# A vision tower on one core: attention in groups of three batches, its scaled maximum made on GpSimd, without filler instructions

## The chip, the cores and the metric

One core of a Trainium2 chip runs one program. The time is the device time of one execution in microseconds (us). The engines run beside one another: TensorE (PE), VectorE (DVE), ScalarE (ACT), GpSimd (POOL) and SyncE (SP, which only issues DMAs). Each takes its own instructions in order and waits on semaphores that others raise.

## The reference

Sixteen images become tokens (38 per image, 256 wide) and pass through two layers. What the change touches is the attention of the second layer, which for each of the 16 batches and 16 heads is

```
q, k, v = tokens @ Wq.T, @ Wk.T, @ Wv.T          # 38 x 256 per batch, heads of 16 columns
s       = q @ k.T                                 # per head, 38 x 38; scaled by 1/4 in the softmax
keep    = s is among the 19 largest of its row, and s / 4 >= the clipped threshold
p       = exp((s - rowmax) / 4) * keep
out     = (p / sum(p)) @ v                        # then @ Wo.T + bo
```

After it come an output projection, a layer normalisation and a mixture of 16 experts.

## The kernel before

The tokens lie in 5 tiles of 128 rows, row number token * 16 + batch. Before the attention a projection makes `qT` and `kT` (columns in the order of batches). Another, `project_v`, makes `v`, which ScalarE copies to `g_tok`; SyncE writes it to `v_dram`, from which `load_v` fetches one batch at a time: 38 rows of 1 KB.

The attention handles one batch at a time. A batch's 16 heads x 38 query rows are 608 rows, held as 5 tiles of 128 partitions. Its steps and engines are:

- POOL `mask_q` (L1755): spreads q over the heads into `qm`. It runs two batches ahead.
- PE `scores` (L788): six products in fp32, two passes each, so 12 matmul instructions with 128 stationary columns and 38 moving ones.
- ACT `copy_scores` (L1113): scores from PSUM to `scS`.
- DVE `topk`: `keep_mask` of the batch before (L1497), then three rounds of `max` (L1520, L1530, L1540) with two rounds of `match_replace` between them (L1525, L1535; each is a value load and a replace), then the threshold `cthr` (L1543). Each round has five instructions, and waits for the round before by `done(c)`. Four small instructions lie between the rounds: the scaled maximum `nb` (L1523), the row sums of the batch before (`sum_probs`, L1502), their reciprocals (`invert_sums`, L1506), and a `memset` of a spare cell (`plain`, L1494).
- ACT `exps` (L1120): five exponentials with `nb` as the bias.
- POOL `mask_p` (L1763): exponential times keep mask; `norm_p` (L1767): times the reciprocal sum.
- PE `turn_probs` (L798): five transposes of a 128 x 38 tile; ACT `copy_probs` (L1132).
- PE `values` (L807): 16 heads, two passes each, 38 stationary columns and 16 moving ones; ACT `copy_o` (L1139).
- PE `turn_out` (L814): two transposes; ACT `copy_oT` (L1147, two instructions) into `xnT`.

TensorE's order is written out: at step k it runs `scores(k)`, `turn_probs(k-2)`, `values(k-3)`, `turn_out(k-4)`. The other engines run two batches per turn of a loop, with the first ones peeled off. When `copy_oT` of the last batch is done, PE begins the output projection (L833, L834).

Of the kernel before, what the change touches and what calls it, by code (L numbers as in the profile page):

```python
# [41 lines left out]
ROW = HG * NV * CW  # L42

# [48 lines left out]
def pipeline_rings(eng, stages, more):  # L92
# [9 lines left out]
    for k in range(max(lag for _, lag in stages)):  # L102
        for fn, lag in stages:
            if k < lag:
                fn(more * RING + (NE + k - lag), (k - lag) % RING)

# [10 lines left out]
def build(nc, a, out):  # L117
    with ExitStack() as ctx:
# [117 lines left out]
        nb, cthr, rinv = sb("nb", [P, 2, 5]), sb("cthr", [P, 2, 5]), sb("rinv", [P, 2, 5])  # L236
# [39 lines left out]
        def value_done(j):  # L276
# [17 lines left out]
        v_loaded = [sem("v_loaded0"), sem("v_loaded1")]  # L294
        qm_zero, qm_ready, sc_mm, sc_ready, nb_ready, keep_ready, exp_ready, pm_ready, rinv_ready, pn_ready = [
            sem(n) for n in ("qm_zero", "qm_ready", "sc_mm", "sc_ready", "nb_ready", "keep_ready", "exp_ready",
                             "pm_ready", "rinv_ready", "pn_ready")]
        top_step, sum_ready = sem("top_step"), sem("sum_ready")
# [75 lines left out]
        def _(sp):  # L374
# [89 lines left out]
            sp.wait_ge(f2_mm, NT)  # L464
            for e in range(EARLY, RING):
                load_w(e, e)
# [6 lines left out]
            def load_v(n, s):  # L473

                if past(n, 2):
                    sp.wait_ge(pv_mm, n - 1)
                sp.dma_start(vS[0:T, s], v_img[n]).then_inc(v_loaded[s], 16)

            pipeline(sp, [(load_v, 0)], B, 2, 2)


# [29 lines left out]
        def _(pe):  # L511
# [269 lines left out]
            def scores(n, s):  # L781
# [11 lines left out]
            def turn_probs(n, s):  # L793
                pe.wait_ge(pn_ready, n + 1)
                if past(n, 2):
                    pe.wait_ge(pt_ready, n - 1)
                for tile in range(5):
                    ins = nc.tensor.transpose(ps(2 + 2 * s, tile * P, (tile + 1) * P, T), pm[:, s, tile], ident[:])  # L798
                ins.then_inc(pt_mm, 1)

            def values(n, s):
                pe.wait_ge(pt_ready, n + 1)
                pe.wait_ge(v_loaded[s], (n - s) * 8 + 16)
                if past(n, 2):
# [110 lines left out]
        def _(act):  # L915
# [192 lines left out]
            def copy_scores(n, s):  # L1108
                act.wait_ge(sc_mm, n + 1)
                if past(n, 2):  # L1110
# [4 lines left out]
            def exps(n, s):  # L1115
                act.wait_ge(nb_ready, n + 1)
                if past(n, 2):
# [5 lines left out]
                if isinstance(n, int) and n == 0:  # L1123
# [3 lines left out]

            def copy_probs(n, s):
                act.wait_ge(pt_mm, n + 1)
                if past(n, 2):  # L1130
                    act.wait_ge(pv_mm, n - 1)
                fn(ptS[0:T, s, 0:NTOK], psum[0:T, (2 + 2 * s) * 512:(2 + 2 * s) * 512 + NTOK], ACT.Copy)\  # L1132
                    .then_inc(pt_ready, 1)

            def copy_o(n, s):
                act.wait_ge(pv_mm, n + 1)
                if past(n, 2):
                    act.wait_ge(ot_mm, n - 1)
                fn(oS[0:T, s], ps(6 + s, 0, D, T), ACT.Copy).then_inc(pv_ready, 1)  # L1139

            def copy_oT(n, s):
                act.wait_ge(ot_mm, n + 1)

                for k in range(KD):
                    flat = xnT[:].rearrange("p k n -> p (k n)")
                    dst = flat[:, bass.DynSlice(n + (B + k * (B + NP)), T, step=B)]
                    ins = fn(dst, ps(6 + s, 256 + k * T, 256 + (k + 1) * T), ACT.Copy)  # L1147
                ins.then_inc(ot_ready, 1)

            pipeline(act, [(copy_scores, 0), (exps, 0), (copy_probs, 2), (copy_o, 3), (copy_oT, 4)], B, 2, 4)  # L1150


# [724 lines left out]
```

## Time and profile before

| what | value |
|---|---|
| median of the runs | 569.85 us (569.54, 569.85, 575.38) |
| the profiled execution's own time | 571.98 us |
| its span in the trace | 570.2 us |
| PE busy | 502.1 us (88%) |
| DVE busy | 324.3 us (57%) |
| POOL busy | 183.3 us (32%) |
| ACT busy | 147.2 us (26%) |

The 1.8 us between the profiled execution's time and its span lie around the span. Shares are means over a program of many stages with different limits; the attention is one stage of them, and its own stretch of the span is what to read. PE's matmuls are pipelined, so PE can count as busy while its clock is at half: the granted clock stands in a column of its own (1.00 is 2.4 GHz, 0.50 is 1.2 GHz).

### The profile page before, as it was taken

The numbers are of one execution on the slowest core, as the hardware profiler recorded it, in microseconds if no ns is written. First come the engines' busy times: TensorE is split into PE (matmuls) and PEld (weight loads), VectorE is DVE, ScalarE is ACT, GpSimd is POOL, SyncE is SP. The second block draws the span as 40 slices with busy tenths as digits, with TensorE's granted clock in tenths as the row PEclk, the third lists the DMA queues.
The fourth block names the chain that finished last, engine by engine and source line by source line (L and its number), as shares of the span: only waits on it lengthen the run. The fifth ranks groups of instructions, "written<-read, shape, count | busy, mean of one in ns | idle before, by whom it ended". The sixth has DMA issues, their size and how long they took to land. (4 is left out here: it accounts for less than half of the span.)

```text
span 570.2 us, 8436 instructions
## 1 busy us (share of the span) xinstructions
PE 502.1 (88%) x2718; PEld 362.6 (64%) x2718; DVE 324.3 (57%) x1216; ACT 147.2 (26%) x402; POOL 183.3 (32%) x206
## 2 busy tenths in 40 slices
PE   3973888989899967899978799999998999999996
PEld 2752345546455554446836689898755659898885
DVE  0368899999999888472833867776332321101012
ACT  1123122232212132343024344434311311112110
POOL 0106575767788671000311434333110030000003
PEclk9977799999999985799978555555555799999999
DMA  8913720304030019300093000000000020079933
GB/s 256 391 45 72 226 72 1 112 1 129 1 115 19 10 25 331 111 2 0 1 358 130 10 7 7 7 9 7 7 0 0 1 70 20 28 252 312 310 118 101
DMA packets 36888, 52.34 MB, mean 92 GB/s; under 512 B 9441, under 2 KB 30379, under 8 KB 35860
## 3 DMA queue, kind: packets, MB, share of 16 engines
q1 hardware_dynamic: 36372, 50.55, 27.1%
q0 software_dynamic: 480, 1.31, 0.8%
q8 instruction: 22, 0.36, 0.3%
q14 instruction: 14, 0.11, 0.1%
HBM read 44.05 MB, written 9.90 MB: 95 GB/s over the span
## 5 line engine op out<-in xcount | busy, mean ns | idle before, releaser
L517 PE MATMUL psum<-r 128*128 128x80 f32 (+2 forms) x432 | 69.8, 319 | 0.7 <-ACT r L1092 0.7
L1719 POOL TENSOR_TENSOR sr<-r 128x512 f32<-128x512 f32 x38 | 48.8, 1284 | 44.0 <-DVE r L1357 44.0
L517 PEld LDWEIGHTS psum<-r 128*128 128x128 f32 (+1 forms) x432 | 57.0, 182 | 8.1 <-ACT r L1092 1.1
L640 PE MATMUL psum<-r,ident 128*128 128x512 f32 x76 | 43.1, 650 | 11.7 <-POOL r L1707 11.6
L1616 DVE TENSOR_TENSOR r<-r,psum 128x320 f32<-128x320 f32 x16 | 7.8, 487 | 78.4 <-ACT r L1184 78.4
L644 PE MATMUL psum<-r,ident 128*128 128x512 f32 x76 | 42.4, 641 | 10.5 <-DVE r L1344 9.9
L788 PE MATMUL psum<-r 128*128 128x38 f32 x192 | 40.5, 389 | 6.1 <-POOL r L1755 5.3
L655 PEld LDWEIGHTS psum<-sr,ident 128*128 128x128 f32 x320 | 40.1, 191 | 8.9 <-issue 7.4
L788 PEld LDWEIGHTS psum<-r 128*128 128x128 f32 x192 | 38.4, 303 | 8.0 <-POOL r L1755 6.2
L655 PE MATMUL psum<-sr,ident 128*128 128x128 f32 (+1 forms) x320 | 42.1, 277 | 0.5 <-POOL sr L1719 0.5
L1707 POOL TENSOR_TENSOR r<-r 128x512 f32<-128x512 f32 x38 | 40.1, 1058 | 0.0
L807 PEld LDWEIGHTS psum<-r 38*38 38x38 f32 x512 | 35.2, 178 | 6.7 <-issue 6.7
L807 PE MATMUL psum<-r 38*38 38x16 f32 x512 | 36.9, 224 | 0.5 <-ACT xnT L1147 0.5
L1639 POOL TENSOR_TENSOR rstd<-ve,neghalf 128x1 f32<-128x1 f32 x20 | 12.6, 632 | 74.8 <-DVE ve L1241 60.3
L640 PEld LDWEIGHTS psum<-r,ident 128*128 128x128 f32 x76 | 12.4, 195 | 37.5 <-POOL r L1707 22.9
L1798 POOL TENSOR_TENSOR cell<-neghalf 128x1 f32<-128x1 f32 x1 | 0.2, 194 | 95.2 <-DMA ys_dram<-r 95.2
L1357 DVE TENSOR_TENSOR r<-r,psum 128x512 f32<-128x512 f32 x38 | 25.9, 683 | 7.1 <-PE psum L644 6.4
L1763 POOL TENSOR_TENSOR r<-r 128x190 f32<-128x190 f32 x16 | 9.4, 586 | 56.1 <-issue 20.9
L1341 DVE TENSOR_TENSOR r<-r,psum 128x512 f32<-128x512 f32 x38 | 26.1, 687 | 2.1 <-ACT psum L996 0.2
L1350 DVE TENSOR_TENSOR r<-sa,psum 128x512 f32<-128x512 f32 x38 | 26.1, 686 | 1.3
L1344 DVE TENSOR_TENSOR r<-r,psum 128x512 f32<-128x512 f32 x38 | 25.8, 679 | 0.0
L1347 DVE TENSOR_REDUCE sa<-r 128x32 f32<-128x512 f32 x38 | 25.8, 678 | 0.0
(244 smaller groups left out, 900.9 us busy)
## 6 DMA issues: line engine op xcount, KB each, us to landing
r<-in_gate_up SPq DMA_DIRECT2D x8, 1024.0 KB, 5.2
r<-in_down SPq DMA_DIRECT2D x12, 512.0 KB, 6.7
packed_dram<-r SPq DMA_DIRECT2D x4, 768.0 KB, 3.2
r<-packed_dram SPq DMA_DIRECT2D x3, 768.0 KB, 5.0
xs_dram<-in_zero SPq DMA_DIRECT2D x16, 128.0 KB, 2.6
w1t<-in_gate_up SPq DMA_DIRECT2D x2, 1024.0 KB, 5.4
sr<-in_down SPq DMA_DIRECT2D x4, 512.0 KB, 7.4
w2t<-in_gate_up SPq DMA_DIRECT2D x2, 1024.0 KB, 7.2
```

What stands on the lines that cost most here:

```text
L517: ins = mm(dst, lhs(k), rhs(k), start=(k == 0), stop=(k == chunks - 1))
L640: mm(ps(x_bank(t), 0, ST), ident[:], kv[t % 2], start=True, stop=False)
L644: mm(ps(x_bank(t), 0, ST), ident[:], decayed[t % 2], start=False, stop=True).then_inc(x_mm, 1)
L655: ins = mm(ps(0, 0, steps * CW), ident[:], src[:, jj, 0:steps * CW], start=(jj == 0), stop=(jj == HD - 1))
L788: ins = mm(ps(s, tile * T, (tile + 1) * T), qm[:, s, at:at + P], kT[:, half * B * T + n * T:half * B * T + (n + 1) * T], start=(i == 0), s ...
L807: ins = mm(ps(6 + s, hh * HD, (hh + 1) * HD, T), ptS[0:T, s, hh * T:(hh + 1) * T], vS[0:T, s, hh * HD:(hh + 1) * HD], start=True, stop=True)
L1341: v.tensor_tensor(s4(prod), s4(before), along_i(awb(t, PA)), ALU.mult).then_inc(scan_step, 1)
L1344: v.tensor_tensor(s4(decayed[t % 2]), s4(before), along_i(awb(t, PW)), ALU.mult)\
L1350: v.tensor_tensor(s4(outer), along_j(sa[:].rearrange("p (h i) -> p h i", h=2)), along_i(awb(t, PB)), ALU.mult).then_inc(scan_step, 1)
L1357: v.tensor_tensor(after, outer, ps(x_bank(t), 0, ST), ALU.add).then_inc(s_ready, 1)
L1707: g.tensor_tensor(s4(kv[t % 2]), along_j(tcol(t, PV)), along_i(tcol(t, PK)), ALU.mult)\
L1719: g.tensor_tensor(dst, s4(state[t % 2]), along_i(tcol(t, PR)), ALU.mult).then_inc(sr_ready, 1)
```

## The change

Batches are grouped: batch 0 alone, then five groups of three (`GB` = 3, `NG` = 6; `members(g)` lists a group's batches). `scores`, `topk`, `exps` and `mask_q` still run for each batch. What is new:

- `mask_p` writes its batch into a third of `pm`'s columns, so that one `turn_probs(g)` transposes five tiles of 128 x 114.
- The probabilities are no longer divided before the product with `v` (`norm_p`, `sum_probs` and `invert_sums` are gone). `vS` gets a 17th column of ones per head, and is block diagonal over the three batches (blocks of zeros and the ones come from a new input, `vblank`, loaded once). `values(g)` has the same 16 heads and two passes, with 38 stationary columns over 114 rows and 51 moving columns; the 17th column of each block is the row sum.
- `divide(g)` on DVE, after `topk` of every third batch, takes the reciprocals of the sums in PSUM and multiplies (two instructions) from PSUM into `oS`. ACT's `copy_o` is gone.
- `turn_out(g)` makes six transposes, `copy_oT(g)` two copies of 114 columns.
- `nb` is made by POOL (`shift`, one batch ahead of `mask_p`), and DVE's `plain` remains only ahead of batch 0.
- `v` is loaded in runs of 64 bytes (16 heads x 38 rows per batch), three DMAs per group, once `values` of the group before is done; `vblank` is loaded ahead of the weights of experts 4 to 7.
- All loops over batches are written out, and TensorE's order is `turn_probs(g)`, `scores(3g+3)`, `values(g)`, `scores(3g+4)`, `scores(3g+5)`, `turn_out(g)`.

The core of the diff:

```diff
+GB = 3
+NG = 1 + (B - 1) // GB
...
-        ex, keep, pm = carve(r2, 4540, 2, 5, T), carve(r2, 4920, 2, 5, T), carve(r2, 5300, 2, 5, T)
-        ptS = carve(r2, 5680, 2, NP)
-        vS, oS = carve(r2, 6960, 2, D), carve(r2, 7472, 2, D)
-        mx = carve(r2, 7984, 2, 5, 24)
-        scS = carve(r2, 8224, 2, 5, T)
+        ex, keep = carve(r2, 4540, 2, 5, T), carve(r2, 4920, 2, 5, T)
+        pm = carve(r2, 5300, 2, 5, GB * T)
+        ptS = carve(r2, 6440, 2, NTOK)
+        vS = carve(r2, 7656, GB, NH, HD + 1)
+        oS = carve(r2, 8472, GB, D)
+        mx = carve(r2, 9240, 2, 5, 24)
+        scS = carve(r2, 9480, 2, 5, T)
...
+            sp.dma_start(vS[0:GB * T], a["vblank"].rearrange("p (b h c) -> p b h c", b=GB, h=NH)).then_inc(v_blank, 16)
...
+            for g in range(NG):
+                if g >= 1:
+                    sp.wait_ge(pv_mm, g)
+                for b, n in enumerate(members(g)):
+                    sp.dma_start(vS[b * T:(b + 1) * T, b, :, 0:HD], v_img[n].rearrange("t (h c) -> t h c", h=NH))\
+                      .then_inc(v_loaded, 16)
...
-            def turn_probs(n, s):
-                pe.wait_ge(pn_ready, n + 1)
-                if past(n, 2):
-                    pe.wait_ge(pt_ready, n - 1)
+            def turn_probs(g):
+                w = len(members(g)) * T
+                pe.wait_ge(pm_ready, GB * g + 1)
+                if g >= 2:
+                    pe.wait_ge(ot_ready, g - 1)
                 for tile in range(5):
-                    ins = nc.tensor.transpose(ps(2 + 2 * s, tile * P, (tile + 1) * P, T), pm[:, s, tile], ident[:])
+                    ins = nc.tensor.transpose(ps(2 + 2 * (g % 2), tile * P, (tile + 1) * P, w),
+                                              pm[:, g % 2, tile, 0:w], ident[:])
                 ins.then_inc(pt_mm, 1)
-            def values(n, s):
-                pe.wait_ge(pt_ready, n + 1)
-                pe.wait_ge(v_loaded[s], (n - s) * 8 + 16)
-                if past(n, 2):
-                    pe.wait_ge(ot_ready, n - 1)
+            def values(g):
+                m = len(members(g))
+                pe.wait_ge(pt_ready, g + 1)
+                pe.wait_ge(v_loaded, 16 * (GB * g + 1))
+                if g >= 1:
+                    pe.wait_ge(pv_ready, g)
                 for hh in range(NH):
-                    ins = mm(ps(6 + s, hh * HD, (hh + 1) * HD, T), ptS[0:T, s, hh * T:(hh + 1) * T],
-                             vS[0:T, s, hh * HD:(hh + 1) * HD], start=True, stop=True)
+                    at = (hh % 8) * m * (HD + 1)
+                    ins = mm(ps(6 + hh // 8, at, at + m * (HD + 1), T), ptS[0:m * T, g % 2, hh * T:(hh + 1) * T],
+                             vS[0:m * T, 0:m, hh], start=True, stop=True)
                 ins.then_inc(pv_mm, 1)
-            def turn_out(n, s):
-                pe.wait_ge(pv_ready, n + 1)
+            def turn_out(g):
+                m = len(members(g))
+                pe.wait_ge(pv_ready, g + 1)
                 for k in range(KD):
-                    ins = nc.tensor.transpose(ps(6 + s, 256 + k * T, 256 + (k + 1) * T),
-                                              oS[0:T, s, k * P:(k + 1) * P], ident[0:T, 0:T])
+                    for b in range(m):
+                        at = P + (k * m + b) * T
+                        ins = nc.tensor.transpose(ps(3 + 2 * (g % 2), at, at + T),
+                                                  oS[0:T, b, k * P:(k + 1) * P], ident[0:T, 0:T])
                 ins.then_inc(ot_mm, 1)
-            for k in range(B + 4):
-                for fn, lag in ((scores, 0), (turn_probs, 2), (values, 3), (turn_out, 4)):
-                    if 0 <= k - lag < B:
-                        fn(k - lag, (k - lag) % 2)
-                if k == 1:
-                    project_v()
-            pe.wait_ge(ot_ready, B)
+            scores(0)
+            scores(1)
+            project_v()
+            scores(2)
+            for g in range(NG):
+                turn_probs(g)
+                scores(GB * g + 3)
+                values(g)
+                scores(GB * g + 4)
+                scores(GB * g + 5)
+                turn_out(g)
...
+            def copy_probs(g):
+                act.wait_ge(pt_mm, g + 1)
+                if g >= 2:
+                    act.wait_ge(pv_mm, g - 1)
+                w = len(members(g)) * T
+                fn(ptS[0:w, g % 2], psum[0:w, (2 + 2 * (g % 2)) * 512:(2 + 2 * (g % 2)) * 512 + NTOK], ACT.Copy)\
+                    .then_inc(pt_ready, 1)
+            def copy_oT(g):
+                act.wait_ge(ot_mm, g + 1)
+                m, first = len(members(g)), members(g)[0]
+                for k in range(KD):
+                    at = P + k * m * T
+                    ins = fn(xnT[:, k, B:B + NTOK].rearrange("p (t b) -> p t b", b=B)[:, :, first:first + m],
+                             ps(3 + 2 * (g % 2), at, at + m * T).rearrange("p (b t) -> p t b", b=m), ACT.Copy)
+                ins.then_inc(ot_ready, 1)
+            for n in range(B):
+                copy_scores(n)
+                if n % GB == 2:
+                    if n >= GB:
+                        copy_oT(n // GB - 1)
+                    copy_probs(n // GB)
+                exps(n)
+                if n == 0:
                     for j in range(NT):
                         act.wait_ge(v_mm, j + 1)
                         fn(g_tok[:, j], ps(6 + j % 2, 0, D), ACT.Copy).then_inc(v_ready, 1)
+            copy_oT(NG - 2)
+            copy_probs(NG - 1)
+            copy_oT(NG - 1)
...
-            def keep_mask(n, s):
+            def keep_mask(n):
+                s = n % 2
+                if n >= 2:
+                    dve.wait_ge(pm_ready, n - 1)
                 v.tensor_tensor(keep[:, s], scS[:, s], cthr[:, s].unsqueeze(2).broadcast_to([P, 5, T]), ALU.is_ge)\
                     .then_inc(keep_ready, 1)
-            def sum_probs(n, s):
-                dve.wait_ge(pm_ready, n + 1)
-                v.tensor_reduce(rinv[:, s], pm[:, s], X, ALU.add).then_inc(sum_ready, 1)
-            def invert_sums(n, s):
-                dve.wait_ge(sum_ready, n + 1)
-                v.reciprocal(rinv[:, s], rinv[:, s]).then_inc(rinv_ready, 1)
-            def topk(n, s):
+            def divide(g):
+                m, first = len(members(g)), members(g)[0]
+                dve.wait_ge(pv_mm, g + 1)
+                if g >= 1:
+                    dve.wait_ge(ot_mm, g)
+                o = psum[0:T, 6 * 512:8 * 512].rearrange("p (a x) -> p a x", a=2)[:, :, 0:8 * m * (HD + 1)]
+                o = o.rearrange("p a (x c) -> p a x c", c=HD + 1)
+                v.reciprocal(rinv[0:T, :, 0:8 * m], o[:, :, :, HD]).then_inc(rinv_ready, 1)
+                dve.wait_ge(rinv_ready, g + 1)
+                for u in range(2):
+                    ins = v.tensor_tensor(
+                        oS[0:T, 0:m, u * P:(u + 1) * P].rearrange("p b (h c) -> p h b c", h=8),
+                        o[:, u, :, 0:HD].rearrange("p (h b) c -> p h b c", h=8),
+                        rinv[0:T, u, 0:8 * m].rearrange("p (h b) -> p h b", h=8).unsqueeze(3)
+                        .broadcast_to([T, 8, m, HD]), ALU.mult)
+                ins.then_inc(pv_ready, 1)
+            def topk(n):
+                s = n % 2
                 sc = [scS[:, s, i] for i in range(5)]
                 done = lambda c: dve.wait_ge(top_step, n * 6 + c)
                 dve.wait_ge(sc_ready, n + 1)
-                if past(n, 1):
-                    done(0)
-                    keep_mask(n - 1, 1 - s)
-                else:
-                    plain()
+                done(0)
+                keep_mask(n - 1) if n else plain()
                 for i in range(5):
                     ins = v.max(mx[:, s, i, 0:8], sc[i])
                 ins.then_inc(top_step, 1)
                 done(1)
-                v.tensor_scalar(nb[:, s], mx[:, s, :, 0], -0.25, None, ALU.mult).then_inc(nb_ready, 1)
                 for i in range(5):
                     ins = v.match_replace(without8[:, i], mx[:, s, i, 0:8], sc[i], NEG)
                 ins.then_inc(top_step, 1)
                 done(2)
-                sum_probs(n - 1, 1 - s) if past(n, 1) else plain()
                 for i in range(5):
                     ins = v.max(mx[:, s, i, 8:16], without8[:, i])
                 ins.then_inc(top_step, 1)
                 done(3)
-                invert_sums(n - 1, 1 - s) if past(n, 1) else plain()
                 for i in range(5):
                     ins = v.match_replace(without16[:, i], mx[:, s, i, 8:16], without8[:, i], NEG)
                 ins.then_inc(top_step, 1)
                 done(4)
-                plain()
                 for i in range(5):
                     ins = v.max(mx[:, s, i, 16:24], without16[:, i])
                 ins.then_inc(top_step, 1)
                 done(5)
                 v.tensor_tensor(cthr[:, s], mx[:, s, :, KEEP - 1], thr5[:], ALU.max).then_inc(top_step, 1)
-            pipeline(dve, [(topk, 0)], B, 2, 2)
+            for n in range(B):
+                topk(n)
+                if n % GB == 0 and n:
+                    divide(n // GB - 1)
             dve.wait_ge(top_step, 6 * B)
-            keep_mask(B - 1, 1)
-            sum_probs(B - 1, 1)
-            invert_sums(B - 1, 1)
+            keep_mask(B - 1)
+            divide(NG - 1)
...
+            def mask_p(n):
+                s = n % 2
+                group, b = group_of(n)
                 pool.wait_ge(exp_ready, n + 1)
                 pool.wait_ge(keep_ready, n + 1)
-                if past(n, 2):
-                    pool.wait_ge(pt_mm, n - 1)
-                g.tensor_tensor(pm[:, s], ex[:, s], keep[:, s], ALU.mult).then_inc(pm_ready, 1)
-            def norm_p(n, s):
-                pool.wait_ge(rinv_ready, n + 1)
-                g.tensor_tensor(pm[:, s], pm[:, s], rinv[:, s].unsqueeze(2).broadcast_to([P, 5, T]), ALU.mult)\
-                    .then_inc(pn_ready, 1)
-            def probs(n, s):
-                mask_p(n, s)
-                if not isinstance(n, int) or n + 2 < B:
-                    mask_q(n + 2, s)
-                norm_p(n, s)
-            mask_q(0, 0)
-            mask_q(1, 1)
-            pipeline(pool, [(probs, 0)], B - 2, 2, 2)
-            probs(B - 2, 0)
-            probs(B - 1, 1)
+                if group >= 2:
+                    pool.wait_ge(pt_mm, group - 1)
+                g.tensor_tensor(pm[:, group % 2, :, b * T:(b + 1) * T], ex[:, s], keep[:, s], ALU.mult)\
+                    .then_inc(pm_ready, 1)
+            def shift(n):
+                s = n % 2
+                pool.wait_ge(top_step, 6 * n + 1)
+                if n >= 2:
+                    pool.wait_ge(exp_ready, n - 1)
+                g.tensor_scalar(nb[:, s], mx[:, s, :, 0], -0.25, None, ALU.mult).then_inc(nb_ready, 1)
+            mask_q(0)
+            mask_q(1)
+            shift(0)
+            for n in range(B):
+                mask_q(n + 2)
+                if n + 1 < B:
+                    shift(n + 1)
+                mask_p(n)
```

## Rows read from the trace of the kernel before

**Rows 1.** Busy time by stretch: us, PE, PEld, DVE, ACT, POOL, PEclk, DMA share, GB/s

```profile
319.30:398.00 78.70, 78.65 (x622) 70.49 (x623) 56.86 (x516) 32.70 (x120) 27.68 (x37) 0.50 0.02 7
414.20:430.00 15.80, 15.80 (x31) 8.39 (x31) 5.70 (x19) 1.42 (x2) 2.50 (x4) 0.50 0.00 0
```

**Rows 2.** Chain that ended last, attention: start us, us, engine, tile, line

```profile
350.93 2.71 PE psum L788 x12
353.64 1.07 PE psum L798 x5
354.71 2.24 PE psum L807 x32
356.94 0.36 PE psum L814 x2
...
414.17 2.08 PE psum L833 x4
```

**Rows 3.** Waits in the stretch 319.3 to 398

```profile
ACT r L1113 <- PE psum L788: 28.1, 12, 2.4
DVE r L1497 <- ACT r L1113: 18.7, 12, 1.7
```

**Rows 4.** Timeline of DVE, one batch: start us, us, line, operation, output and input

```profile
312.20 0.36 DVE L1497 TENSOR_TENSOR r<-r,cthr 128x190 f32<-128x190 f32 x1 [3.47 <-ACT r L1113]
312.47 0.59 DVE L1520 MAX8 r<-r 128x8 f32<-128x38 f32 x5
313.09 0.21 DVE L1523 TENSOR_SCALAR nb<-r 128x5 f32<-128x5 f32 x1
313.22 0.08 DVE L1525 MATCH_VALUE_LOAD r<-r 128x8 f32 x1
...
314.17 0.35 DVE L1502 TENSOR_REDUCE rinv<-r 128x5 f32<-128x190 f32 x1
314.44 0.58 DVE L1530 MAX8 r<-r 128x8 f32<-128x38 f32 x5
315.06 0.19 DVE L1506 RECIPROCAL rinv<-rinv 128x5 f32<-128x5 f32 x1
315.17 0.05 DVE L1535 MATCH_VALUE_LOAD r<-r 128x8 f32 x1
...
316.10 0.20 DVE L1540 MAX8 r<-r 128x8 f32<-128x38 f32 x1
316.12 0.06 DVE L1494 MEMSET cell<- 128x1 f32 x1
316.21 0.48 DVE L1540 MAX8 r<-r 128x8 f32<-128x38 f32 x4
316.73 0.16 DVE L1543 TENSOR_TENSOR cthr<-r,thr 128x5 f32<-128x5 f32 x1
317.04 0.36 DVE L1497 TENSOR_TENSOR r<-r,cthr 128x190 f32<-128x190 f32 x1 [0.15 <-DVE cthr L1543]
```

**Rows 5.** A DVE product that reads PSUM, by line: ns minimum/median/maximum

```profile
L1616 DVE TENSOR_TENSOR r<-r,psum x16: 486/487/489, 472.2 to 553.2; 128x320 f32<-128x320 f32 x16
```

**Rows 6.** Groups by line and form, POOL: busy us, mean ns, idle before

```profile
L1763 POOL TENSOR_TENSOR r<-r 128x190 f32<-128x190 f32 x16 | 9.4, 586 | 56.1 <-issue 20.9 <-PE psum L798 18.5 <-DVE r L1497 16.8
L1798 POOL TENSOR_TENSOR cell<-neghalf 128x1 f32<-128x1 f32 x1 | 0.2, 194 | 95.2 <-DMA ys_dram<-r 95.2
```

**Rows 7.** SP's line L434, the scan's output: five DMAs in runs of 128 bytes

```profile
DMA to landing us min/median/max: 2.0/2.5/5.3
```

**Rows 8.** Timeline of the stage's end, DVE and ACT

```profile
403.47 0.36 DVE L1497 TENSOR_TENSOR r<-r,cthr 128x190 f32<-128x190 f32 x1
403.72 0.67 ACT L1132 ACTIVATE r<-psum 38x608 f32<-38x608 f32 x1 [1.34 <-PE psum L798]
```

**Rows 9.** Timeline around the copies of v, SP and ACT

```profile
307.25 5.05 SPq L469 DMA_DIRECT2D v_dram<-g_tok  x5
...
311.84 0.32 ACT L1113 ACTIVATE r<-psum 128x190 f32<-128x190 f32 x1
```

More of the change, by code:

```diff
@@ L105, in pipeline_rings, with group_of, members @@
                 fn(more * RING + (NE + k - lag), (k - lag) % RING)
+def group_of(n):
+    return (n + GB - 1) // GB, (n - 1) % GB if n else 0
+def members(g):
+    return range(GB * g - GB + 1, GB * g + 1) if g else range(1)
 def scan_groups(j, group):
@@ L235, in build @@
         fst = sb("fst", [P, NT, 6])
-        nb, cthr, rinv = sb("nb", [P, 2, 5]), sb("cthr", [P, 2, 5]), sb("rinv", [P, 2, 5])
+        nb, cthr, rinv = sb("nb", [P, 2, 5]), sb("cthr", [P, 2, 5]), sb("rinv", [P, 2, 8 * GB])
         lg, oh, rt1 = sb("lg", [P, NT, NE]), sb("oh", [P, NT, NE]), sb("rt1", [P, NT, NE])
@@ L779, in project_v, with scores @@
                           lambda k: wat[:, 2, k], KD).then_inc(v_mm, 1)
-            def scores(n, s):
+            def scores(n):
+                if n >= B:
+                    return
+                s = n % 2
                 pe.wait_ge(qm_ready, n + 1)
-                if past(n, 2):
+                if n >= 2:
                     pe.wait_ge(sc_ready, n - 1)
@@ L828, in _ @@
+            pe.wait_ge(ot_ready, NG)
             for j in range(NT):
@@ L1113, in copy_scores, with exps @@
                 fn(scS[:, s].rearrange("p i k -> p (i k)"), ps(s, 0, 5 * T), ACT.Copy).then_inc(sc_ready, 1)
-            def exps(n, s):
+            def exps(n):
+                s = n % 2
                 act.wait_ge(nb_ready, n + 1)
-                if past(n, 2):
+                if n >= 2:
                     act.wait_ge(pm_ready, n - 1)
@@ L1126, in exps @@
                         fn(g_tok[:, j], ps(6 + j % 2, 0, D), ACT.Copy).then_inc(v_ready, 1)
[L1128 to L1150, printed above, removed]
+            copy_oT(NG - 2)
+            copy_probs(NG - 1)
+            copy_oT(NG - 1)
             load_table(ACT.Sigmoid)
@@ L1747, in _, with mask_q @@
             mask = cst[:, C_HM:C_HM + HG].unsqueeze(1).unsqueeze(3).broadcast_to([P, KD, HG, T])
-            def mask_q(n, s):
-                if past(n, 2):
+            def mask_q(n):
+                if n >= B:
+                    return
+                s = n % 2
+                if n >= 2:
                     pool.wait_ge(sc_mm, n - 1)
-                src = qT[:, :, bass.ds(n * T, T)].unsqueeze(2).broadcast_to([P, KD, HG, T])
+                src = qT[:, :, n * T:(n + 1) * T].unsqueeze(2).broadcast_to([P, KD, HG, T])
                 dst = qm[:, s].rearrange("p (k n) -> p k n", k=KD)[:, :, 0:HG * T]
@@ L1756, in mask_q @@
                     .then_inc(qm_ready, 1)
-            def mask_p(n, s):
+            def mask_p(n):
+                s = n % 2
+                group, b = group_of(n)
                 pool.wait_ge(exp_ready, n + 1)
                 pool.wait_ge(keep_ready, n + 1)
-                if past(n, 2):
-                    pool.wait_ge(pt_mm, n - 1)
-                g.tensor_tensor(pm[:, s], ex[:, s], keep[:, s], ALU.mult).then_inc(pm_ready, 1)
-            def norm_p(n, s):
-                pool.wait_ge(rinv_ready, n + 1)
-                g.tensor_tensor(pm[:, s], pm[:, s], rinv[:, s].unsqueeze(2).broadcast_to([P, 5, T]), ALU.mult)\
-                    .then_inc(pn_ready, 1)
-            def probs(n, s):
-                mask_p(n, s)
-                if not isinstance(n, int) or n + 2 < B:
-                    mask_q(n + 2, s)
-                norm_p(n, s)
-            mask_q(0, 0)
-            mask_q(1, 1)
-            pipeline(pool, [(probs, 0)], B - 2, 2, 2)
-            probs(B - 2, 0)
-            probs(B - 1, 1)
+                if group >= 2:
[3 more added lines that the diff above has]
+            def shift(n):
+                s = n % 2
+                pool.wait_ge(top_step, 6 * n + 1)
+                if n >= 2:
+                    pool.wait_ge(exp_ready, n - 1)
[8 more added lines that the diff above has]
+                mask_p(n)
             for j in range(NT):
@@ L1836 @@
     cst[:, C_HM:C_HM + HG] = np.arange(P)[:, None] // HD == np.arange(HG)
+    vblank = np.zeros((GB, T, GB, NH, HD + 1), np.float32)
+    for b in range(GB):
+        vblank[b, :, b, :, HD] = 1
     arrays = {
@@ L1848 @@
         "tri": np.triu(np.ones((P, P), np.float32), 1),
-        "cst": cst,
+        "cst": cst, "vblank": vblank.reshape(GB * T, -1),
         "zero": np.zeros((P, D), np.float32),
```

20 lines of the change are left out of this document (8 added, 12 removed).

## The prediction, made before the changed kernel ran

> **What bounds the kernel now.** I looked first for the stretch that the change touches. The attention runs from the first scores at about 302.5 us to the output projection, whose first product starts at 414.17 [rows 2]. In its steady part, 319.3 to 398.0, PE is busy 78.65 of 78.70 us, at a granted clock of 0.50 (1.2 GHz, half of the full clock), while DVE is busy 56.86, ACT 32.70 and POOL 27.68 [rows 1]. The chain of waits names PE too: from batch to batch it goes through scores 2.71, transposes 1.07, values 2.24 and turned outputs 0.36, in sum 6.38 us, and through nothing else [rows 2]. The waits confirm it from the other side: ACT waits for PE's scores 28.1 us, and DVE waits for ACT's copy of them 18.7 us, in 12 waits [rows 3]. So PE is the bound and DVE is next, with 1.56 us to spare per batch. What the change takes from PE counts only until DVE is late, and then DVE's own work per batch sets the pace. That is the number to work out with care.
>
> **PE after the change.** The scores stay: three batches, 3 x 2.71 = 8.13 us per group. A group of three now has one set of five transposes instead of three. Each still moves 128 columns, with 114 stationary ones in place of 38; I take 1.25 us where a set took 1.07. The 32 passes of the values are run once per group. A pass took 2.24 / 32 = 0.070 us with 38 stationary and 16 moving columns; the new one has 38 and 51. The nearest rows at this clock are that one (the floor, 0.070) and the transposes, which have 38 and 128 and take 1.07 / 5 = 0.214 [rows 2]. If the moving columns alone set a long pass, 51 of them take 51 / 128 x 0.214 = 0.085; on a straight line between the two rows they take 0.115. I take 0.09, so 2.9 us per group (ends 2.2 and 3.7). Six turned outputs at 0.18 make 1.1. The sum is 8.13 + 1.25 + 2.9 + 1.1 = 13.4 us per group, where three batches took 19.1.
>
> **DVE after the change.** One batch that waits for nobody shows the cost: from `keep_mask` at 312.20 to the next at 317.04, 4.84 us [rows 4]. Out of it go `nb`, from 313.09 to the next start at 313.22 (0.13); the row sums, 314.17 to 314.44 (0.27); and the reciprocals, 315.06 to 315.17 (0.11). The `memset` gives nothing: the maxima around it start 0.11 apart (316.10, 316.21), as five in 0.59 do elsewhere, and it ran inside at 316.12. That leaves 4.84 - 0.51 = 4.33; I take 4.35. What the trace does not show is a `max` or `match_replace` that itself follows the wait for the round before, since until now a small instruction always stood between. An instruction that follows such a wait starts 0.03 us after the end of the one awaited (312.47 + 0.59, then 313.09). `keep_mask`, which has two waits, started 0.15 after `cthr`'s end (316.73 + 0.16, then 317.04). So each of four waits costs between nothing more and 0.12 more; I take nothing, and keep 4 x 0.12 x 15 = 7.2 us for the upper end. A gain from it is excluded, since the round before must end either way. `keep_mask` gets a third wait, long fulfilled; with the same 0.1 it is 1.6 us at the upper end, nothing at the lower.
>
> `divide` comes once per group. Its reciprocals have 48 elements: with 0.19 for five [rows 4] and about a nanosecond per further element (a product of 190 elements takes 0.36 [rows 4], one of 320 takes 0.487 [rows 5]), 0.24, and 0.03 for the wait. Its two products have 384 elements out of PSUM each: 0.487 + 64 x 0.001 = 0.55, of which the next instruction overlaps the last 0.08 or so, as the maxima's start shows that instructions overlap (`keep_mask` lasts 0.36 and the first maximum starts after 0.27 [rows 4]). So 0.27 + 2 x 0.47 = 1.2. While it runs, `cthr` is awaited anyway, which saves 0.2. Net 1.0 per group. So DVE takes 3 x 4.35 + 1.0 = 14.05 us per group, over PE's 13.4: **DVE becomes the bound**, by a small margin.
>
> **Is DVE ever kept waiting?** I followed a group with zero at the start of `topk(3g+1)`. `keep_mask` and the first maxima end at 0.9. POOL's `shift` is not in the trace; its ends are 0.19 and 0.59, POOL's sum of one column and its product of 190, and I take 0.3, as its five columns are nearest to the one [rows 6]. `mask_p` stands behind `shift` on POOL's queue and takes 0.59, so it ends at 1.9, 0.7 later than it did; behind it stand the next `mask_q` and, on PE, `turn_probs`, `scores(3g+3)` and all else. Those run to 3.15 and 5.9; `values` to 8.8; the two further scores to 11.5 and 14.3; `turn_out`, which awaits `divide` at 14.05, to 15.4. The next `turn_probs` may start at 14.05 + 1.9 = 16.0, so PE keeps 0.6 us in hand. Scores are needed, copied, at 8.7, 14.05 and 18.4, and are there by 6.9 (behind `exps` of the batch before), 11.9 and 17.0. `exps` is later by what `shift` is; that lies behind the rest of `topk`, with 1.4 us to spare, and costs 1:1 beyond that. `copy_o` leaves ACT and no one misses it. On SP the `vblank` load (114 rows x 816 x 4 bytes = 0.37 MB) goes ahead of the weights of four experts (6.3 MB by their shapes), which is 6% more to move before the `v` stores; these come only at 307.25, when `v` is there [rows 9].
>
> **Start, end and sum.** `topk(1)` still starts at 312.20, since ACT copies `v` before the scores of batch 1, which end at 312.16 [rows 9]. From there: 15 batches x 4.35 = 65.2, and four divides of 1.0 on the way, to 381.4. Then the tail, one after another: the fifth divide 1.0, `keep_mask` 0.46 with its wait, `mask_p` 0.7, `turn_probs` 1.35, `copy_probs` 0.7 (0.67 now [rows 8]), values with their issue 3.3, the last divide 1.4, `turn_out` 1.3, `copy_oT` 0.8: 11.0. The projection starts at 392.4 instead of 414.17, 21.7 us sooner. (Before, it took 10.7 from the last `keep_mask` at 403.47 [rows 8] to the projection.) Nothing behind it awaits a load that is not long there, so it carries to the end: 571.98 - 21.7 = 550.3 for the profiled execution. That one lay 2.1 above the median of the runs, 569.85, so I give **548.5**.
>
> **A rule against it.** The `v` loads are now 608 runs of 64 bytes per batch. The nearest row is the output of the scan, up to 1024 runs of 128 bytes, which landed in 2.0 to 5.3 us [rows 7]; per run that is at most 5.2 ns, so 608 take 2.0 to 3.2, and three in a row at most 9.5. From the end of `values(g)` at 8.8 to the next at 14.05 + 5.9 there are 11.1 us, and 4.2 more before `divide` would stand still. So the sum has nothing for it. The Trainium skill, "DMA: Bandwidth & Descriptors", Specifications, asks for at least 512 bytes per transfer and says that below that the DMA engine does a read-modify-write. If each run so cost what 512 bytes cost, a load would be like one of 0.31 MB, an estimate from that page. It is why the second rival below has a chance at all.
>
> **The rivals.** (1) *The waits without a small instruction ahead of them are dear*: up to 7.2 + 1.6 us as above, and the time is 553 to 557. For it speaks the gap of 0.15 at `keep_mask`; against it, all gaps of 0.03. (2) *Slower: the v loads*. They decide from 15.3 us per group on, and every further microsecond comes five times, since DVE stands at `divide` with `topk` behind it. For a loss of 1% they would have to eat 21.7 + 5.7 = 27.4 us, 5.5 per group, so 20.8 per group or 11.4 ns per run, over twice the slowest row: 575 or more. (3) *PE stays the bound*: if the 51-column pass cost as much as the dearest pass of the stage, 2.71 / 12 = 0.226, values take 7.2, PE's group 17.7, and five groups cost 18 us more: 567. The transposes with more columns on the moving side speak against it. (4) *The clock comes back*: with a full clock in the tail and in the projection (15.8 us at 0.50 [rows 1]) some 2.7 + 7.9 us more are gained: 538. Against it: PE was busy throughout that projection and its clock did not rise.
>
> **How the numbers follow.** Forecast as worked out, 544 to 553: 0.68. Rival 1: 0.15. Rival 2: 0.04. Rival 3: 0.05. Rival 4: 0.08. The range 540 to 558 holds the forecast, the first rival with all its bounds, and a clock that comes back late in the projection; what is left out is about 0.17. A measurement of this kernel tells about 1% (5.7 us) from no change: under 564.1 lie the forecast, rivals 1 and 4, and a small part of rival 3, 0.92; within 1% most of rival 3, 0.05; slower 0.03.
>
> **What would show it.** In the changed trace DVE should have no idle time between `topk(1)` and the last divide, 4.35 us from `keep_mask` to `keep_mask`, and 1.0 more in every third batch. PE should be idle a few per cent of the stage, ahead of `turn_probs`, with the clock at 0.50, and passes of values near 0.09 us. The projection should start near 392.4. It is wrong if `max` or `match_replace` starts more than 0.05 after the round before, if DVE waits at `divide` for `values`, or if the last copy comes well before or after 392.

## The result and the profile after

| | before | after |
|---|---|---|
| median of the runs | 572.62 us (569.54 to 577.21, 4 runs) | 547.32 us (545.59 to 548.76, 4 runs) |
| ratio, 95% interval | | 0.955 (0.947 to 0.964) |
| profiled execution: span | 570.2 us | 544.4 us |
| start of the execution to the first scores | 302.6 us | 299.4 us |
| first scores to the first product of the output projection ("the stretch") | 111.6 us | 89.3 us |
| from there to the end | 156.0 us | 155.7 us |

The forecast was 548.5, within 540 to 558. The median before is now one of four runs, one more than ahead of the prediction. Of the 25.8 us between the two spans, 22.3 lie in the stretch, 3.1 ahead of it and 0.4 behind. The 3.1 have nothing to do with the change: in the projections of the first layer TensorE's granted clock came up for good some 10 us sooner in this execution (at 227.3 instead of 237.6), and in four later executions of ungrouped kernels, whose code up to there is the same, the first scores came at 297.6 to 298.9, sooner still. The rows are for the same two slices of either kernel (us, PE, PEld, DVE, ACT, POOL, PEclk, DMA share, GB/s). First the kernel before:

```profile
220.00:230.00 10.00, 7.48 (x20) 4.92 (x19) 6.75 (x24) 2.64 (x5) 2.52 (x4) 0.50 1.05 391
230.00:245.00 15.00, 12.96 (x53) 7.15 (x52) 7.47 (x12) 6.85 (x14) 0.65 (x1) 0.86 0.15 54
```

and the changed one:

```profile
220.00:230.00 10.00, 6.96 (x22) 4.46 (x21) 7.63 (x26) 3.34 (x8) 2.51 (x4) 0.64 1.05 392
230.00:245.00 15.00, 13.27 (x58) 7.62 (x59) 9.41 (x11) 8.32 (x16) 0.65 (x1) 1.00 0.17 58
...
319.30:378.00 58.70, 49.40 (x300) 46.05 (x300) 55.66 (x479) 21.96 (x89) 22.47 (x36) 0.50 0.09 10
388.70:404.50 15.80, 15.77 (x30) 8.36 (x31) 5.70 (x19) 1.49 (x2) 2.52 (x4) 0.50 0.00 0
```

The last two answer to [rows 1]. PE was busy 78.65 of 78.70; now it is 49.40 of 58.70, and DVE 55.66. The clock is 0.50 as before, and the output projection takes 15.8 us, as it did. The timeline of DVE shows the new pace (it answers to [rows 4]); the threshold of batch 5 and the start of batch 6 stand first, the threshold of batch 6 and the division behind them:

```profile
331.03 0.17 DVE L1583 TENSOR_TENSOR cthr<-r,thr 128x5 f32<-128x5 f32 x1
331.29 0.36 DVE L1534 TENSOR_TENSOR r<-r,cthr 128x190 f32<-128x190 f32 x1
331.56 0.59 DVE L1564 MAX8 r<-r 128x8 f32<-128x38 f32 x5
332.19 0.09 DVE L1568 MATCH_VALUE_LOAD r<-r 128x8 f32 x1
...
335.37 0.17 DVE L1583 TENSOR_TENSOR cthr<-r,thr 128x5 f32<-128x5 f32 x1
335.45 0.45 DVE L1544 RECIPROCAL rinv<-psum 38x48 f32<-38x48 f32 x1
335.93 1.01 DVE L1547 TENSOR_TENSOR r<-psum,rinv 38x384 f32<-38x384 f32 x2
336.87 0.34 DVE L1534 TENSOR_TENSOR r<-r,cthr 128x190 f32<-128x190 f32 x1
```

From `cthr` to `cthr` 4.34 us, and no line has idle time noted. The value load starts 0.04 after the maxima (331.56 + 0.59, then 332.19), with nothing ahead of it. `cthr` (335.37) to the next `keep_mask` is 0.26 without a division (331.03 to 331.29) and 1.50 with one (335.37 to 336.87), so a division costs 1.24 net. PE's timeline over one group, from its transposes (L816) to the next:

```profile
338.64 1.32 PE L816 MATMUL psum<-ident,r 128*114 128x128 f32 x5 [0.78 <-POOL r L1810]
339.81 2.78 PE L805 MATMUL psum<-r 128*128 128x38 f32 x12
342.52 2.94 PE L828 MATMUL psum<-r 114*38 114x51 f32 x32
345.39 2.78 PE L805 MATMUL psum<-r 128*128 128x38 f32 x12
348.50 2.78 PE L805 MATMUL psum<-r 128*128 128x38 f32 x12 [0.33 <-POOL r L1800]
351.25 0.86 PE L838 MATMUL psum<-ident,r 38*128 38x38 f32 x6
352.89 0.46 PE L816 MATMUL psum<-ident,r 128*114 128x128 f32 x1 [0.78 <-POOL r L1810]
```

A group takes 14.25 us. PE waits 0.78 ahead of the transposes and 0.33 for a spread q, so 13.1 are its own. The chain of waits, where one might look for the bound, is misleading here:

```profile
356.40 0.13 POOL nb L1818
356.53 0.07 issue
356.60 0.59 POOL r L1810
357.18 1.17 POOL r L1800
358.35 2.34 issue
```

It names POOL and a nameless 2.34 us per batch. Those are DVE's rounds that wait on one another: POOL's next step awaits DVE's maxima, and from `topk(1)` to the last division but one DVE has no wait that the timeline notes. Here the engine without idle time is the bound, not the one that the chain names: work added to it lengthens every batch (`nb_on_vector` below).

### The profile page after: what moved, and what is told of

It reads as the page before. It is cut to its first block and busy times, and to the rows that moved or that the text cites. A ratio compares the mean times of both kernels' runs of the same rounds, so it can differ in the third digit from the quotient of the medians.

```text
span 544.4 us, 7302 instructions
## 1 busy us (share of the span) xinstructions
PE 467.1 (86%) x2348; PEld 335.8 (62%) x2348; DVE 324.0 (60%) x1168; ACT 132.6 (24%) x356; POOL 178.3 (33%) x206
## 5 line engine op out<-in xcount | busy, mean ns | idle before, releaser
L1150 ACT ACTIVATE r<-r,nb 128x38 f32<-128x38 f32 x80 | 19.1, 314 | 41.1 <-POOL nb L1818 41.1
L1381 DVE TENSOR_REDUCE sa<-r 128x32 f32<-128x512 f32 x38 | 25.8, 679 | 0.0
L569 PE MATMUL psum<-r 128*128 128x256 f32 x60 | 15.8, 418 | 9.1 <-DMA r<-in_tok_cls 9.1
L1800 POOL TENSOR_TENSOR r<-r,cst 128x608 f32<-128x608 f32 x16 | 19.3, 1212 | 9.4 <-issue 9.4
```

The costliest lines, as they stand in the source:

```text
L1800: g.tensor_tensor(dst.rearrange("p k (h q) -> p k h q", h=HG), src, mask, ALU.mult)\
```

## The experiments

A column holds what the profile of each kernel shows: the stretch as above, its part from the second batch's `keep_mask` on ("from batch 1": the time before that depends on TensorE's clock during the projection of v and was 9.6 us where its mean over that time was 0.82 and 11.3 where it was 0.70, in kernels with the same start), and the pace from `keep_mask` to `keep_mask`. Where the pace has two values, the larger holds the division of a group of three. Each ratio is to runs of the kernel before that were made beside that kernel (medians 569.9 to 570.6 for the experiments).

| kernel | median, us | ratio to before (95%) | stretch | from batch 1 | pace, us |
|---|---|---|---|---|---|
| before | 572.62 | | 111.6 | 102.0 | 6.37 (mean) |
| after | 547.32 | 0.955 (0.947 to 0.964) | 89.3 | 79.7 | 4.34, 5.58 |
| nb_on_vector | 549.02 | 0.959 (0.953 to 0.965) | 92.6 | 81.3 | 4.45, 5.69 |
| fillers_back | 547.32 | 0.957 (0.951 to 0.963) | 91.1 | 79.8 | 4.35, 5.60 |
| before_vector_only | 570.53 | 1.000 (0.996 to 1.003) | 113.9 | 102.6 | 6.37 |
| values_twice | 550.50 | 0.966 (0.958 to 0.974) | 94.0 | 82.8 | 4.34, 5.59 |
| transposes_thrice | 549.69 (one) | | 93.1 | 81.8 | 4.34, 5.59 |
| before_half_values | 560.17 | 0.984 (0.982 to 0.987) | 102.8 | 91.5 | 5.68 (mean) |
| half_values_mask_q_first | 552.31 | 0.968 (0.963 to 0.973) | 95.1 | 85.4 | 5.30 (mean) |
| mask_q_late | 569.50 | 1.000 (0.997 to 1.003) | 112.4 | 101.1 | 6.14 |
| before_mask_q_first | 568.44 | 0.997 (0.994 to 1.001) | 112.1 | 100.8 | 6.37 (mean) |
| v_loads_twice | 568.90 | 0.997 (0.994 to 1.000) | 110.8 | 101.2 | 4.35, 8.99 |
| tail_order | 550.20 | 0.965 (0.959 to 0.970) | 90.1 | 78.8 | 4.34, 5.58 |
| early_and_tail | 543.67 | 0.954 (0.951 to 0.956) | 85.3 | 79.1 | 4.34, 5.59 |

**nb_on_vector.** In `topk`, after `done(1)`; on POOL, `shift` is gone:

```diff
+                v.tensor_scalar(nb[:, s], mx[:, s, :, 0], -0.25, None, ALU.mult).then_inc(nb_ready, 1)
-                if n + 1 < B:
-                    shift(n + 1)
```

> The grouped kernel, with the scaled maximum made on VectorE again and the GpSimd step gone. Its stretch from the first scores to the first product of the output projection took 89.3 us (111.6 before the change). Theory A (VectorE sets the pace of the grouped kernel, and every instruction of its that starts between two rounds counts in full): 0.13 us more per batch over 15 batches, so 91.2 us, and 4.47 us from one keep mask to the next instead of 4.34. Theory B (the chain over GpSimd sets it: masked probabilities behind the scaled maximum): the exponentials and the masked probabilities come earlier, and the stretch gets shorter by 2 us or more. Within a run's own spread, total times differ by about 2 us in either case.

The pace is 4.45, 0.11 more, and the part from batch 1 is 1.6 us longer. A holds, with 0.11 for 0.13; B, a gain, does not. (The stretch came out 92.6 instead of 91.2 because the time before batch 1 was 11.3 us here.)

**fillers_back.** After each of `done(1)` to `done(4)`:

```diff
+                plain()
```

> The grouped kernel, with a memset of one spare cell on VectorE ahead of each of the four rounds that follow a wait. Theory A (such a memset runs inside the start of the next round): stretch 89.3 us, plus at most 1, and 4.34 us per batch. Theory B (each takes its own 0.06 us or more): 60 of them, 3.6 to 6 us more, 4.6 us or more per batch. Theory C (the wait is cheaper behind a small instruction): less than 4.3 us per batch.

A holds: 0.01 us per batch, so the memsets neither cost nor help.

**before_vector_only.** In the ungrouped kernel, `nb` by POOL's `shift(n + 1)` ahead of `mask_p(n)`, no `plain` behind `done(4)`, and the loops written out:

```diff
-            pipeline(dve, [(topk, 0)], B, 2, 2)
+            for n in range(B):
+                topk(n, n % 2)
```

> The kernel before, one batch at a time, with only VectorE relieved: scaled maximum on GpSimd, no memsets, all loops over batches written out as in the changed kernel. Theory A (TensorE sets the pace without groups): stretch 111.6 us within 1, 6.37 us per batch. Theory B (the gain came from VectorE's shorter batch or from the loops): 0.13 to 0.5 us less per batch over 15 batches, so 104 to 110 us.

The pace is 6.37 still. What was taken from DVE is worth nothing without the groups.

**mask_q_late.** The grouped kernel with POOL's queue in its old order:

```diff
             for n in range(B):
-                mask_q(n + 2)
                 if n + 1 < B:
                     shift(n + 1)
                 mask_p(n)
+                mask_q(n + 2)
```

> The grouped kernel, with one step of GpSimd's queue put back where it was before the change: the spreading of q for batch n + 2 behind the masked probabilities of batch n instead of ahead of the scaled maximum of batch n + 1. No instruction is added or taken away. Theory A (the changed kernel gains only because this step is off the loop scores, copy, maxima, scaled maximum, masked probabilities, spread q, scores): from a batch's start its spread q for the next is ready 0.3 + 0.6 + 0.35 + 0.6 + 1.2 = 3.0 us later, scores at half clock 2.7 and the copy 0.4 follow, so about 6.1 us per batch instead of 4.34, and a stretch of 108 to 114 us: nearly the whole gain is gone. Theory B (grouping alone makes the gain, the order on GpSimd is free): stretch 89 to 91 us.

A holds: 569.5 us, the whole gain is gone, with the same instructions. One turn of the loop in its timeline:

```profile
345.81 0.24 POOL L1818 TENSOR_SCALAR nb<-r 128x5 f32<-128x5 f32 x1 [4.18 <-DVE r L1564]
346.01 0.59 POOL L1810 TENSOR_TENSOR r<-r 128x190 f32<-128x190 f32 x1
346.55 1.21 POOL L1800 TENSOR_TENSOR r<-r,cst 128x608 f32<-128x608 f32 x1
...
347.82 2.78 PE L805 MATMUL psum<-r 128*128 128x38 f32 x12 [3.36 <-POOL r L1800]
...
350.64 0.33 ACT L1142 ACTIVATE r<-psum 128x190 f32<-128x190 f32 x1 [3.36 <-PE psum L805]
351.00 0.36 DVE L1534 TENSOR_TENSOR r<-r,cthr 128x190 f32<-128x190 f32 x1 [1.89 <-ACT r L1142]
...
351.95 0.24 POOL L1818 TENSOR_SCALAR nb<-r 128x5 f32<-128x5 f32 x1 [4.18 <-DVE r L1564]
```

Scaled maximum, masked probabilities, spread q, scores, copy, keep mask and maxima, scaled maximum: 6.14 us, each waiting for the one before, while PE and DVE both idle.

**before_mask_q_first.** The other half of the question, in the ungrouped kernel:

```diff
             def probs(n, s):
+                if not isinstance(n, int) or n + 2 < B:
+                    mask_q(n + 2, s)
                 mask_p(n, s)
-                if not isinstance(n, int) or n + 2 < B:
-                    mask_q(n + 2, s)
```

> The kernel before, one batch at a time and whole, with one step of GpSimd's queue moved: the spreading of q for batch n + 2 ahead of the masked probabilities of batch n. It is the fourth case beside the kernel before (neither grouped nor this order), the changed kernel (both) and the grouped kernel with the old order (569.5 us, no gain left). Theory A (TensorE's 6.37 us per batch bound the kernel before, and the loop of 5.7 to 6.1 us through this step lies just below, so both must go): 6.37 us per batch, no change of the total within 0.5%. Theory B (the order alone makes the gain): 4.8 to 5.3 us per batch, a total of 550 to 555 us.

A holds. Its stretch from 330 to 390 us shows why:

```profile
330.00:390.00 60.00, 60.00 (x486) 53.24 (x486) 43.84 (x384) 25.14 (x94) 20.93 (x28) 0.50 0.02 7
```

PE is busy all 60 us. Neither the groups nor this order alone gains; both together take 22 us off the stretch. The step of POOL's queue is a change by itself, which the title does not name.

**before_half_values** makes the ungrouped kernel's products for 8 of 16 heads (half of the output left out), and **half_values_mask_q_first** the same with the edit of `before_mask_q_first`:

```diff
-                for hh in range(NH):
+                for hh in range(NH // 2):
```

> The kernel before, with the products of probabilities and v made for 8 of the 16 heads only (the other half of the output is left out): 1.12 us less of TensorE's time per batch. Theory A (TensorE sets the pace without groups, and VectorE's 4.84 us per batch are next): 6.37 - 1.12 = 5.25 us per batch, over some 14 batches 15 to 17 us less, stretch 95 to 97 us. Theory B (it is a chain of waits across engines rather than TensorE's own time): less than half of that.

> The kernel before, one batch at a time, with 8 of the 16 heads' products of probabilities and v (half of the output left out), and with the spreading of q for batch n + 2 ahead of the masked probabilities of batch n on GpSimd's queue. With the half products alone the pace was 5.69 us per batch. Theory A (that pace is the loop of scores, copy, keep mask, masked probabilities, spread q; TensorE's own 5.25 lies just below): 5.25 to 5.3 us per batch, stretch 6 us less than with the half products alone, counted from the second batch's keep mask. Theory B (something else holds it): 5.69 again.

Of 1.12 us taken from PE per batch only 0.69 came out, and PE was busy 56.93 of 60 us (330 to 390). Both theories for the first run missed it: at 5.68 another loop was next, above PE's own 5.25. The chain of `before_half_values` names it, from scores (L788) over their copy, the keep mask, the masked probabilities (L1763) and the spread q (L1755) to the next scores:

```profile
350.65 2.79 PE psum L788 x12
...
353.46 0.34 ACT r L1113
...
353.92 0.37 DVE r L1497
...
354.54 0.54 POOL r L1763
355.08 1.18 POOL r L1755
...
356.31 1.32 PE psum L788 x6
```

With the order changed the pace fell to 5.30, near PE's 5.25, and PE was busy all of the 50 us from 330 to 380. So the kernel before had three bounds close together: PE at 6.37, the loop at 5.7, DVE at 4.84.

**values_twice** and **transposes_thrice** add PE work to the grouped kernel:

```diff
-                for hh in range(NH):
+                for hh in (*range(NH), *range(NH)):
```
```diff
-                for tile in range(5):
+                for tile in 3 * list(range(5)):
```

> The grouped kernel, with the 32 passes of the values run twice for every group (same result), 2.94 us more of TensorE's time per group. Theory A (TensorE has 0.8 to 1.0 us in hand per group of 14.25): TensorE becomes the bound again at 16.2 to 16.5 us per group, so 2.0 to 2.2 more in each of some four groups and the whole 2.9 in the tail, stretch 100 to 101.5 us. Theory B (TensorE is the bound already, through its order and waits): 2.9 in every group and in the tail, 104 us. Theory C (TensorE has several us in hand): only the tail, 92 us.

> The grouped kernel, with each group's five transposes made three times (same result), 2.7 us more of TensorE's time per group at half clock. With the values made twice the clock came up to a mean of 0.61 to 0.67 and the pace did not change, so that run does not tell how much TensorE has in hand. Theory A (0.8 to 1.0 us in hand at a clock of 0.50): if the clock stays at 0.50, a group takes 15.9 to 16.2 us instead of 14.25; if it comes up again, 14.25 and the clock's row shows it. Theory B (several us in hand even at 0.50): 14.25 at a clock of 0.50.

Inconclusive. The pace stayed at 4.34 and 5.59 in both; only the tail grew, by 3.1 and 2.1 us, which is the size of theory C for `values_twice`. But the clock did not stay at 0.50, as a slice of `values_twice` shows:

```profile
330.00:360.00 30.00, 27.49 (x243) 26.11 (x242) 28.46 (x244) 11.08 (x45) 12.46 (x19) 0.61 0.09 9
```

With the added passes the clock came up for parts of the time, so these runs do not tell what the passes would cost at 0.50. How much PE has in hand at 0.50 is read from its timeline (0.78 + 0.33 = 1.1 us per group) and not shown by a run.

**v_loads_twice.** Behind each load of v a second one into a spare tile, awaited too:

```diff
+                    sp.dma_start(spare.rearrange("p (h c) -> p h c", h=NH)[:, :, 0:HD],
+                                 v_img[n].rearrange("t (h c) -> t h c", h=NH)).then_inc(v_loaded, 16)
-                pe.wait_ge(v_loaded, 16 * (GB * g + 1))
+                pe.wait_ge(v_loaded, 32 * (GB * g + 1))
```

> The grouped kernel, with every load of v made twice (the second time into a spare tile, and awaited like the first): six DMAs of 608 runs of 64 bytes per group instead of three. Each occupies SyncE's queue for about 2.1 us. Theory A (three loads need some 8 of the 11.3 us between the products of two groups, so they are hidden with about 3 us to spare): six need 14 to 15 us, 3 to 4 too many; VectorE still has about 4 us until it would stand at the division, so 0 to 1.5 us per group, stretch 89 to 96 us. Theory B (a rule by which short runs are dear: the loads are near the limit already): six cost their whole 6.3 us more per group, stretch 115 us or more. Theory C (loads land as quickly as rows of 1 KB): no change at all, and the products of a group never wait for them.

Between A and B: nearly the whole gain is gone. A group in the middle takes 17.7 us (two batches of 4.35 and one of 8.99), 3.4 more than 14.25. That makes about half of the 21.5 us by which the stretch grew; the other 10 lie behind the last `keep_mask`, from where it takes 19.05 us to the projection instead of 9.09, as the last group's products wait for their six loads too. From its timeline:

```profile
350.25 2.91 PE L831 MATMUL psum<-r 114*38 114x51 f32 x32 [5.04 <-issue]
...
353.19 0.23 SPq L493 DMA_DIRECT2D r<-v_dram  x1
...
362.39 2.33 SPq L496 DMA_DIRECT2D bonus<-v_dram  x1
...
368.01 2.91 PE L831 MATMUL psum<-r 114*38 114x51 f32 x32 [5.13 <-issue]
```

The six loads need 14.8 us from the end of one group's products (353.2) to the start of the next (368.0); A's estimate of 14 to 15 was right, its stretch of 89 to 96 us was not. A set 4 us of DVE's slack against the excess in every group. The loads and the products that free their buffer are a loop of their own, 14.8 + 2.9 = 17.7, and slack elsewhere pays for a loop's excess once, not on every turn.

**tail_order** and **early_and_tail.** The first moves `keep_mask(B - 1)` ahead of `divide(NG - 2)` and the last transposes and their copy ahead of `turn_out(NG - 2)` and its copy. The second also lets ACT start batches 1 and 2 between its copies of v:

```diff
+            copy_scores(0)
+            exps(0)
+            copy_scores(1)
+            copy_v(0, 2)
+            exps(1)
+            copy_scores(2)
+            copy_v(2, NT)
```

> The grouped kernel, with the last keep mask ahead of the division of the last group but one, and on TensorE and ScalarE the last group's transposes and copy ahead of the turned outputs of the one before. Theory A (the end is one chain: keep mask, masked probabilities, transposes, copy, products, division, turned outputs): the division of 1.2 to 1.3 us leaves it, stretch 88.0 us. Theory B (the products wait for the division anyway, as both use the same banks): no change.

> As the kernel with the changed end, and with the start reordered: ScalarE copies the scores of batches 1 and 2 between its copies of v, TensorE makes the scores of batch 2 in the midst of the projection of v and those of batch 4 ahead of the first products. Theory A (VectorE sets the pace, so its 3.6 us of idle time between batches 0 and 1 count in full): 3 to 3.6 us more are gained, stretch 84.5 to 85 us and a total 4.5 us under that of the changed kernel. Theory B (v comes later by as much, and the first group's products wait for it): the gain at the start is lost again by batch 5, stretch 88 us.

The part from batch 1 fell by 0.9 us where 1.3 were expected; the total says nothing on so small a step (behind the stretch that execution took 161.0 us instead of 155.7). With the new start `keep_mask` of batch 0 stands right behind its threshold:

```profile
308.36 0.17 DVE L1600 TENSOR_TENSOR cthr<-r,thr 128x5 f32<-128x5 f32 x1
308.63 0.36 DVE L1551 TENSOR_TENSOR r<-r,cthr 128x190 f32<-128x190 f32 x1
```

It comes 6.2 us after the first scores instead of 9.6, the stretch is 85.3, 4.0 shorter (3.5 of it at the start), and the total 543.67 us. That is 0.954 of the kernel before; against the changed kernel, beside which it was not timed, a gain is not shown, as the two ratios' intervals overlap.

## Why the prediction was right, and where it missed

- *PE bounds the kernel before, DVE is next.* The first half holds (`before_vector_only`, `before_mask_q_first`: 6.37 whatever else is eased). The second ("DVE is next, with 1.56 us to spare per batch") missed a step: between PE's 6.37 and DVE's 4.84 lay the loop through POOL at 5.7. The rows hold it: `mask_q` stands behind `mask_p` on POOL, and scores wait for it. The walk through a group used the new order of POOL's queue and so came out right, but the order was not listed as an edit, and no rival was made from it. It is the condition of the whole gain (`mask_q_late`: 6.14 us per batch and a ratio of 1.000): that the forecast held is owed to this order being in the change, and that it mattered was nowhere said.
- *PE's group 13.4 us:* 13.1. A pass of the values takes 2.94 / 32 = 0.092 us, as taken.
- *DVE's batch 4.35:* 4.34. Nothing was lost by rounds that follow a wait directly; the range's upper end, rival 1, did not come about.
- *A division 1.0 net:* 1.24. The reciprocal was mis-sized: 0.45 us for 48 elements instead of 0.24, as a product's nanosecond per element was taken for it. A group so takes 14.25, not 14.05.
- *`shift` 0.3 us:* 0.23, and hidden, as said.
- *`topk(1)` starts behind the copies of v:* so it did, after 3.6 us of idle time.
- *From there to the projection 80.2 us:* 79.7. The 15 batches took 65.1. The four divisions on the way took 4.2 instead of 4.0: three of 1.24 and the first, over one batch, 0.52. The tail with the fifth was 10.3 instead of 11.0, mostly because the last turned outputs and their copy took 0.90 and 0.47 instead of 1.3 and 0.8.
- *The total 548.5:* 547.32, and that it came so near is in part luck. The profiled execution was forecast at 550.3 and took 546.25, of whose 4.1 us less 3.1 lie ahead of the stretch. It lay 1.1 below the median of its runs, where the forecast took over the 2.1 above from the kernel before. The two misses, 4.1 too high and 3.2 too low, nearly cancel. (Its last sum also slipped: 550.3 - 2.1 is 548.2, not 548.5.) What the argument itself gave, 21.7 us off the stretch, was 22.3.
- *Rival 2, the loads of v.* Hidden, as said, but the point from which they decide was put wrong, at 15.3 us per group. Loads and products are a loop of their own, as `v_loads_twice` shows, so it is 14.25 - 2.94 = 11.3. The three loads of a group need 7.8 us of that, from the first one's issue at 345.49 to their last packet at 353.32, within the 9.5 that the prediction allowed. The Trainium skill ("DMA: Bandwidth & Descriptors", Specifications) asks for at least 512 bytes per transfer for line rate. The trace agrees that short runs are dear for their bytes: a run of 64 bytes took 11 ns (mean of 1824) and a row of 1 KB before the change 48, a quarter of the time for a sixteenth of the bytes. A run did not cost what 512 bytes cost, however, which would be some 24 ns by half of that row, an estimate. No run here shows what makes short runs dear.
- *Rival 3, PE stays the bound.* It did not: a pass with 51 moving columns took 0.092 us, not 0.226.
- *Rival 4, the clock.* It did not come back in this kernel's tail or projection (0.50 in both). Differences of the clock ahead of the stage, such as the 3.1 us above, are as large as the 2.1 us that were allowed between the profiled execution and the median.

## What to carry to other kernels

When one engine is the bound, list every loop of waits that closes over the same batch, and each engine's order in it: the largest of them, not the next engine's busy time, is what is left when the bound is eased. A step moved within a queue is an edit with a price of its own, even where no instruction is added. Slack off a loop pays for that loop's excess only once.

## What the runs showed that was not expected

- A load of v in 608 runs of 64 bytes that stands right behind another holds SyncE's queue for 2.0 to 2.7 us, the first of a group 0.23 to 0.27. Before the change two loads of 38 rows of 1 KB, one right behind the other, held it 0.27 and 0.28.
- A reciprocal of 48 elements out of PSUM takes 0.45 us and one of 16 takes 0.24, so 6.4 ns per element more, where a product costs about 1 ns.
- With more work on TensorE per group, 2.6 us of transposes or 2.9 of products at half clock, its mean granted clock rose from 0.50 to between 0.56 and 0.80 in slices from 330 to 380 us, and the pace stayed as it was.
